# Dense features in free rows of z, one half matmul of layer 1 behind each group, and item copies on a fourth row group

**Trace summary.** The page is one execution under the profiler, slowest core; times in us unless marked ns, Lnnn a source line. Parts: engine busy times, 40 slices in busy tenths (PEclk is TensorE's granted clock), DMA queues, the critical chain, the costliest instruction groups (busy, mean ns, idle before and its releaser), DMA issues.

```text
span 203.8 us, 2970 instructions
## 1 busy us (share of the span) xinstructions
PE 176.9 (87%) x1216; PEld 58.2 (29%) x1216; DVE 142.4 (70%) x136; ACT 28.1 (14%) x39; POOL 116.0 (57%) x120
## 2 busy tenths in 40 slices
PE   0093987899889898889988999999999989999895
PEld 0030432233222121123322332423434323232440
DVE  0073899899499979978992989897866565754500
ACT  0057140200101110020001100111002111111413
POOL 3777877778777777777777777777122202204000
PEclk9999999999999999999999999999999999999999
DMA  5999995101000000000000000001000000000000
GB/s 185 377 376 363 349 404 142 16 13 18 13 13 15 13 16 13 16 13 13 13 13 16 14 15 13 16 13 13 3 2 0 0 0 3 0 0 0 3 0 0
DMA packets 7519, 12.75 MB, mean 63 GB/s; under 512 B 2929, under 2 KB 5681, under 8 KB 6994
## 3 DMA queue, kind: packets, MB, share of 16 engines
q1 hardware_dynamic: 3266, 9.01, 12.1%
q0 software_dynamic: 3456, 1.78, 5.3%
q10 hardware_dynamic: 784, 1.78, 2.5%
HBM read 12.56 MB, written 0.00 MB: 62 GB/s over the span
## 4 chain that ended last, share of the span: by engine, by line
PE 45%; POOL 38%; issue 12%; DMA 2%; ACT 1%
POOL rows_sb L310 38%; PE u_ps L550 16%; PE z_ps L564 13%; PE spare_ps L584 10%; PE u_ps L613 3%; PE u_ps L607 2%; DMA rows_sb<-in_tbl,ids_sb 1%; DMA ids_sb<-in_ids 1%; PE spare_ps L620 1%; PE u_ps L532 1%; ACT z_sb L383 1%; ACT y_sb L420 0%
## 5 line engine op out<-in xcount | busy, mean ns | idle before, releaser
L455 DVE TENSOR_TENSOR product_sb<-u_ps,e_sb 128x1024 f32<-128x1024 f32 x95 | 112.0, 1218 | 30.9 <-PE u_ps L550 30.9
L310 POOL DMA_INDIRECT rows_sb<-in_tbl,ids_sb x108 | 105.6, 978 | 35.4 <-issue 32.6
L550 PE MATMUL u_ps<-e_sb,w_sb 32*128 32x512 f32 (+2 forms) x380 | 65.1, 637 | 6.0 <-DVE product_sb L455 3.7
L564 PE MATMUL z_ps<-product_sb,summing_sb 128*32 128x512 f32 x380 | 50.9, 604 | 0.0
L322 POOL TENSOR_TENSOR partial_sb<-stage_sb,partial_sb 128x512 f32<-128x512 f32 x8 | 10.2, 1270 | 37.0 <-ACT stage_sb L368 37.0
L550 PEld LDWEIGHTS u_ps<-e_sb,w_sb 32*128 32x128 f32 (+2 forms) x380 | 19.0, 183 | 32.7 <-DVE product_sb L455 18.9
L584 PE MATMUL spare_ps<-z_sb,w_sb 128*128 128x256 f32 x80 | 25.5, 419 | 0.8 <-ACT z_sb L383 0.8
L441 DVE TENSOR_SCALAR one_hot_sb<-half_ids_sb,row_marks_sb 128x2048 bf16<-128x2048 f16 x26 | 18.3, 752 | 4.3 <-ACT half_ids_sb L362 3.4
L584 PEld LDWEIGHTS spare_ps<-z_sb,w_sb 128*128 128x128 f32 x80 | 12.6, 188 | 27.2 <-issue 23.4
L564 PEld LDWEIGHTS z_ps<-product_sb,summing_sb 128*32 128x32 f32 x380 | 7.6, 107 | 35.8 <-DVE product_sb L455 23.5
L496 PE MATMUL u_ps<-dense_sb,w_dense_sb 16*128 16x512 f32 x8 | 7.2, 1076 | 9.8 <-DMA b_sb<-in_b 9.8
(11 more groups left out here) (25 smaller groups left out, 45.7 us busy)
## 6 DMA issues: line engine op xcount, KB each, us to landing
rows_sb<-in_tbl,ids_sb POOLq DMA_INDIRECT x108, 2.3
w_sb<-in_w SPq DMA_DIRECT2D x1, 1536.0 KB, 6.8
w_sb<-in_short_ids SPq DMA_DIRECT2D x1, 1024.0 KB, 5.6
z_sb<-in_short_ids SPq DMA_DIRECT2D x1, 1024.0 KB, 8.1
table_sb<-in_set ACTq DMA_DIRECT2D x2, 512.0 KB, 10.0
product_sb<-in_short_ids SPq DMA_DIRECT2D x1, 1024.0 KB, 13.4
table_sb<-in_set ACTq DMA_DIRECT2D x1, 640.0 KB, 11.2
w_sb<-in_w_slabs SPq DMA_DIRECT2D x1, 640.0 KB, 11.5
```

The lines of the kernel that those rows point to most:

```text
L310: pool.indirect_dma_start(rows_sb[:, g, t, q, :], None, tables[k], bass.IndirectOffsetOnAxis(ap=ids_sb[:, t, k:k + 1], axis=0),).then_inc( ...
L455: dve.tensor_tensor(product_sb[:, k % PRODUCT_SLOTS], u_ps[:, ENTRY["unit", k] % RING], factor, ALU.mult).then_inc(multiplied, 1)
L550: last = nc.tensor.matmul(u_ps[:, ENTRY["unit", k] % RING, half, :], w_sb[row:row + rows, slab, :], e_sb[row:row + rows, n, :], start=True ...
L564: last = nc.tensor.matmul(z_ps[DIM * group:DIM * (group + 1), :], summing_sb[:, DIM - row:2 * DIM - row], product_sb[:, (t // 2) % PRODUCT ...
```

**Timings so far.**

| | before |
|---|---|
| median of 3 runs | 207.68 us (205.83 to 207.96) |
| the profiled execution's own time | 206.15 us |
| its span | 203.8 us |
| PE busy | 176.9 us (87%) |
| DVE busy | 142.4 us (70%) |
| POOL busy | 116.0 us (57%) |
| ACT busy | 28.1 us (14%) |
| chain that ended last | PE 45%, POOL 38%, issue 12%, DMA 2%, ACT 1% |

**Reference program.**

```python
def _L0_rec_ref(inputs, w):
    p = inputs[:, ROW, :]          # all 741 pairs i < j of the 39 items
    q = inputs[:, COL, :]
    return jnp.einsum('bpc,apc,bpa->bp', p, w, q)
e = jnp.stack([tbl_0[ids[:, 0]], ..., tbl_38[ids[:, 38]]], axis=1)   # 512 x 39 x 32
z = _L0_rec_ref(e, L0_rec_w)                                        # 512 x 741
h = jnp.concatenate([z, dense_ctx], axis=1)                         # 16 dense features: 757
h = jnp.maximum(h @ W_top1 + b_top1, 0.0)                           # 757 x 512
h = jnp.maximum(h @ W_top2 + b_top2, 0.0)                           # 512 x 256
y = h @ W_top3                                                      # 256 x 1
```

**Change tried.**

- The 16 dense features are copied into unused rows of the first and the last chunk of z by matmuls with a 0/1 matrix (`placing`), and their rows of the layer-1 weights go with those chunks. The four dense matmuls at the start and their four ScalarE moves are gone.
- ScalarE no longer waits for the dense matmuls before it halves the ids. The loads are issued in another order, and the activation table is loaded ahead.
- Each chunk of z but the last has its 8 half-batch matmuls of layer 1, one behind each group from the places in `FILL_FROM`; the last group takes three. Each result of a chunk leaves `spare_ps` by itself: four with the bias into `partial_sb`, sixteen into 12 slots in the tables' space, for GpSimd to add. VectorE adds none of them.
- In the last block every fourth tile reads a copy of its item that ScalarE has made on partitions 96 to 127. The tile of 128 rows stands in the first group instead of the last.

```diff
@@ -49,20 +49,24 @@
     tiles, groups, slabs = [], [], 0
     for n in range(BLOCKS):
         count = items_of(n)
-        block = []
+        at = QUAD * n
+        crossing, inner = [], []
         for m in range(n):
             for q in range(count):
-                pairs = {s: (QUAD * m + s, QUAD * n + q) for s in range(QUAD)}
-                block.append((m, n, DIM * q, DIM, slabs, pairs))
-            slabs += 1
-        at = QUAD * n
+                pairs = {s: (QUAD * m + s, at + q) for s in range(QUAD)}
+                crossing.append((m, n, DIM * q, DIM, False, slabs + m, pairs))
+        inside = [(0, {1: 0, 2: 0, 3: 1}), (2, {0: 3, 1: 2, 3: 2})] if n < LAST_BLOCK else [(0, {0: 2, 1: 0, 2: 1})]
+        for first, slots in inside:
+            rows = LANES // len(inside)
+            inner.append((n, n, DIM * first, rows, False, slabs + n, {s: (at + s, at + q) for s, q in slots.items()}))
         if n < LAST_BLOCK:
-            for first, inside in ((0, {1: 0, 2: 0, 3: 1}), (2, {0: 3, 1: 2, 3: 2})):
-                block.append((n, n, DIM * first, 2 * DIM, slabs, {s: (at + s, at + q) for s, q in inside.items()}))
+            block = crossing + inner
         else:
-            inside = {0: 2, 1: 0, 2: 1}
-            block.append((n, n, 0, LANES, slabs, {s: (at + s, at + q) for s, q in inside.items()}))
-        slabs += 1
+
+            late = [t if k % QUAD < QUAD - 1 else t[:2] + (DIM * LAST_ITEMS, DIM, True) + t[5:]
+                    for k, t in enumerate(crossing[:-LAST_ITEMS])]
+            block = crossing[-LAST_ITEMS:] + inner + late
+        slabs += n + 1
         units = [len(tiles) // 2 + k for k in range(len(block) // 2)]
         tiles += block
         groups.append([units[k:k + 2] for k in range(0, len(units), 2)])
...
-FILL_PARTS = [(6, 0, 1, (0, 1)), (8, 1, 2, (2, 3)), (9, 0, 1, (4,))]
+DENSE_CHUNKS = (0, Z_CHUNKS - 1)
+
+
+def dense_places():
+    used = {(z_place(t)[0], DIM * z_place(t)[1] + z_place(t)[2] + s) for t, tile in enumerate(TILES) for s in tile[6]}
+    free = {c: [row for row in range(LANES) if (c, row) not in used] for c in DENSE_CHUNKS}
+    first = [(DENSE_CHUNKS[0], row) for row in free[DENSE_CHUNKS[0]]][:DENSE // 2]
+    return first + [(DENSE_CHUNKS[1], row) for row in free[DENSE_CHUNKS[1]]][:DENSE - len(first)]
+
+
+DENSE_PLACES = dense_places()
+assert len(DENSE_PLACES) == DENSE
+
+
+FILL_FROM = [(4, 2), (5, 5), (7, 1), (8, 2), (9, 1)]
...
 def plan_fills():
     fills = {}
-    for part, (n, k, each, chunks) in enumerate(FILL_PARTS):
-        waiting = [("fill", part, m, c, half) for m in range(M1) for c in chunks for half in range(HALVES)]
-        while waiting:
-            taken = fills.setdefault((n, k), [])
-            taken += waiting[:each]
-            del waiting[:each]
-            k += 1
-            if k == len(GROUPS[n]) and n < LAST_BLOCK:
-                n, k = n + 1, 0
+    for c, (n, k) in enumerate(FILL_FROM):
+        for m in range(M1):
+            for half in range(HALVES):
+                fills.setdefault((n, k), []).append(("fill", m, c, half))
+                if (n, k) != (LAST_BLOCK, len(GROUPS[LAST_BLOCK]) - 1):
+                    n, k = (n, k + 1) if k + 1 < len(GROUPS[n]) else (n + 1, 0)
     return fills
...
-    group(LAST_BLOCK, len(GROUPS[LAST_BLOCK]))
...
-def last_of_part(step):
-    return step[0] == "fill" and step[3] == FILL_PARTS[step[1]][3][-1] and step[4] == HALVES - 1
+def ends_part(step):
+    return step[0] == "fill" and step[3] == HALVES - 1
 
 
 HOT_SLOTS = 4
 HOTS_AHEAD = 3
 SPLIT_AT = 4
-STAGE_SLOTS = 2
+STAGE_SLOTS = 12
...
+        def stage(k):
+
+            slot = k % STAGE_SLOTS
+            tensor = (table_sb, rest_sb)[2 * slot // STAGE_SLOTS]
+            at = BATCH * (slot % (STAGE_SLOTS // 2))
+            return tensor[:, at:at + BATCH]
...
-            staged = 0
             pool.wait_ge(partials_kept, M1)
-            for step in STEPS:
-                if last_of_part(step) and step[1]:
-                    m = step[2]
-                    pool.wait_ge(parts_staged, staged + 1)
-                    if staged >= M1:
-                        pool.wait_ge(parts_added, staged - M1 + 1)
-                    pool.tensor_tensor(partial_sb[:, m, :], stage_sb[:, staged % STAGE_SLOTS, :],
-                                       partial_sb[:, m, :], ALU.add).then_inc(parts_added, 1)
-                    staged += 1
+            for k in range(PARTS - M1):
+                m = k % M1
+                pool.wait_ge(parts_staged, k + 1)
+                if k >= M1:
+                    pool.wait_ge(parts_added, k - M1 + 1)
+                pool.tensor_tensor(partial_sb[:, m, :], stage(k), partial_sb[:, m, :], ALU.add).then_inc(parts_added, 1)
...
-            for s in range(2):
-                load_short_ids(s)
-            for n in range(2):
-                load_w(n)
+            load_short_ids(0)
+            load_short_ids(1)
+            load_w(0)
+            load_w(1)
             sp.dma_start(identity_sb[:], identity).then_inc(identity_loaded, 16)
+            load_w(2)
+            load_short_ids(2)
             sp.dma_start(summing_sb[:], summing).then_inc(summing_loaded, 16)
-            for s in range(2, len(LOOK_BLOCKS)):
-                load_short_ids(s)
-            for n in range(2, 6):
+            for n in range(3, 6):
                 load_w(n)
             sp.wait_ge(ids_halved, 1)
             sp.dma_start(w1_sb[:], w1).then_inc(w1_loaded, 16)
             for n in range(6, BLOCKS):
                 load_w(n)
...
-            def stage_part(staged):
-                act.wait_ge(partials_made, M1 + staged + 1)
-                if staged >= STAGE_SLOTS:
-                    act.wait_ge(parts_added, staged - STAGE_SLOTS + 1)
-                act.activation(stage_sb[:, staged % STAGE_SLOTS, :], spare_ps[:], ACT.Copy).then_inc(parts_staged, 1)
+            def keep_part(m, c):
+                act.wait_ge(partials_made, M1 * c + m + 1)
+                if c == 0:
+                    act.wait_ge(tail_loaded, TAIL_LOADS)
+                    act.activation(partial_sb[:, m, :], spare_ps[:], ACT.Identity,
+                                   bias=b1_sb[:, m:m + 1]).then_inc(partials_kept, 1)
+                    return
+                k = M1 * (c - 1) + m
+                if k >= STAGE_SLOTS:
+                    act.wait_ge(parts_added, k - STAGE_SLOTS + 1)
+                act.activation(stage(k), spare_ps[:], ACT.Copy).then_inc(parts_staged, 1)
+
+            def copy_last(q):
+                act.wait_ge(blocks_kept, BLOCKS)
+                act.activation(copies_sb[DIM * LAST_ITEMS:LANES, q, :], e_sb[DIM * q:DIM * (q + 1), LAST_BLOCK, :],
+                               ACT.Copy).then_inc(copies_kept, 1)
...
+            act.dma_start(table_words(table_sb, 0), set_tables[0]).then_inc(tables_loaded[0], 16)
+            act.dma_start(row_marks_sb[:], row_marks).then_inc(marks_loaded, 16)
             act.dma_start(dense_sb[:], dense_t).then_inc(dense_loaded, 16)
-            act.dma_start(w1_dense_sb[:], w1_dense).then_inc(dense_loaded, 16)
-            act.dma_start(b1_sb[:], b1).then_inc(dense_loaded, 16)
-            for s in range(2):
+            act.dma_start(placing_sb[:], placing).then_inc(dense_loaded, 16)
+            for s in range(1, len(LOOK_BLOCKS)):
                 act.dma_start(table_words(table_sb, s), set_tables[s]).then_inc(tables_loaded[s], 16)
-            act.dma_start(row_marks_sb[:], row_marks).then_inc(marks_loaded, 16)
-            for s in range(2, len(LOOK_BLOCKS)):
-                act.dma_start(table_words(table_sb, s), set_tables[s]).then_inc(tables_loaded[s], 16)
-            act.wait_ge(dense_loaded, DENSE_LOADS)
-            for m in range(M1):
-                act.wait_ge(dense_made, m + 1)
-                act.activation(partial_sb[:, m, :], dense_ps[m], ACT.Identity,
-                               bias=b1_sb[:, m:m + 1]).then_inc(dense_kept, 1)
+            act.preload_act_table(ACT.Relu)
             for s in range(2):
                 halve_ids(s)
-            staged = 0
             for step in STEPS:
                 if step[0] == "look" and step[2] == 0 and 1 <= step[1] < len(LOOK_BLOCKS) - 1:
                     halve_ids(step[1] + 1)
-                elif last_of_part(step) and step[1]:
-                    stage_part(staged)
-                    staged += 1
+                elif ends_part(step):
+                    keep_part(step[1], step[2])
                 elif step[0] in ("keep", "turn"):
                     keep_block(step[1])
+                    if step[1] == LAST_BLOCK:
+                        for q in range(LAST_ITEMS):
+                            copy_last(q)
                 elif step[0] == "sum" and step[1] in Z_LAST_ROUND:
                     keep_z(Z_LAST_ROUND.index(step[1]))
-            act.wait_ge(tail_loaded, TAIL_LOADS)
...
-            def keep_partial(m):
-                dve.wait_ge(partials_made, m + 1)
```

(107 more changed lines are left out.)

**Outcome.** Run time went down by 2.9%.

The changed kernel takes 201.07 us (median of 4 runs, 200.95 to 201.26) against 207.28 us of the kernel before (median of 4, 205.83 to 207.96; the 207.68 us above is the median of the first three). The ratio is 0.971, with a 95% interval of 0.9655 to 0.9766.

A forecast was written before the change was run, and what follows sets the result against it. Gathers bound the kernel up to 107.88 us, TensorE after; 3.7 + 0.9 + 4.2 - 0.2 - 0.5 - 0.5 = 7.6 us off 207.7 gives about 200; predicted 199.8 us, range 197.0 to 202.8.

The forecast's parts named there:

- The head is hidden: Ahead of block 7's transpose: what is won on the mask stage's 3.41 us wait should vanish in the gather wait; counted as nothing.
- The diff leaves the gathers alone: Up to 107.88 us GpSimd's gathers set the pace; the change does not touch them, so no gain or loss there.
- The strongest way to slower: Earlier layer-1 weight loads stretch each of 80 gathers ahead of block 7 by 0.15 us: 12 us more, 212; slower 0.03.
- Half matmuls spread out: Blocks 7 and 8: seven groups drop one of two (3.1 us), the first both (0.5), block 7 one (0.1); together 3.7.
- The wait for z: First group of block 9, the last: 4.39 us against 3.53 later; the excess 0.86 waits for chunk 4; 0.9 won.
- The copies: Block 9: eight contractions per group fall from 1.91 to 1.07 us; five later groups save 4.2 us.
- The second dense placing: An added cost of 0.5 us, set against the savings in block 9.
- The end: End of block 9: three half matmuls with one exposed copy, some 1.4 us more; shorter last contraction wins 0.9.

**Why the prediction held in range and direction, and which step failed.**

The forecast was 199.8 us with a range of 197.0 to 202.8; measured were 201.07. The gain is 6.2 us between the medians where about 8 were forecast. That the time came so near is partly luck: the forecast left out a delay of 2.6 us, but the medians differ by 1.5 us more than the spans of the two profiled executions. Had they differed by the spans' 4.7 us alone, the time would have been 202.6 us, just inside the range.

**The main cause.** The kernel is faster because TensorE's sequence behind the transpose of block 7 is 7.3 us shorter (88.6 instead of 95.9 us), and 2.6 us of that are lost because the gathers that this transpose waits for start late: the spans differ by 4.7 us (203.8 and 199.1). Two parts of the change carry the gain. Each was undone alone in the changed kernel: the copies of the last block's items on a fourth row group (partitions 96 to 127) were worth 5.0 us between block 7 and the end, and the new places of the layer-1 half matmuls 3.3. Against them stands the second placing of dense features with 1.0, and 5.0 and 3.3 less 1.0 give the 7.3.

**The head is hidden: right.** The prediction counted nothing for the earlier masks, as TensorE waited 1.74 us for a gather ahead of block 7. With nothing changed in the kernel before but the ids halved ahead of the dense moves, the masks began 3.9 us earlier and it took 205.67 instead of 206.04 us.

**"The diff leaves the gathers alone": this step failed.** It leaves their instructions alone, but puts a 512 KB table load at the head of ScalarE's queue, issued at 0.73 us, next to the 54 KB of ids that every gather needs, issued at 0.74 on SyncE's. The ids took 4.0 us to land instead of 2.2, the first gather 1.72 us instead of 1.09, and block 7's transpose came at 110.52 instead of 107.88. With only the three small loads put back ahead of that table load, it came at 107.63 and the kernel took 197.96 us (0.9574 of the kernel before beside it, where the changed kernel had 0.971), the best of this study. The Trainium skill, DMA: Bandwidth & Descriptors, section "Issuing engines are not separate DMA queues", says that DMAs from the scalar, sync and gpsimd engines end on the same 16 DMA engines and interleave with each other. By that rule a first place on one queue does not protect a load from what another queue issues; the landing times here agree: 4.0, 4.4, 4.1 and 4.0 us in the four traces with the table load first, 2.2, 2.1 and 2.2 in the three without. The eightieth gather started at 107.06 to 109.46 us in those four and at 104.57 to 105.47 in these three. So the late start is no chance of one execution, though some of its size is: the way from the second gather to the eightieth took between 100.0 and 102.0 us. The same load order put into the kernel before cost 1.4 us by the ratio (0.4 to 2.4), which confirms the direction; why it was less than 2.6 is not explained.

**The strongest way to slower: it did not happen.** The prediction feared that earlier layer-1 weight loads would stretch each gather by 0.15 us. The 0.15 us were not drawn from a row. In the changed kernel that load was issued at 9.58 us instead of 19.55, and from the second gather to the eightieth it took 101.0 us, where the kernel before took 100.9. With nothing but the ids halved earlier in the kernel before, the load was issued at 8.20 us and block 7's transpose came at 107.15 us, not later than before.

**Half matmuls spread out: right, in size too.** The prediction had one half matmul of layer 1 behind each group of block 8 instead of two. Forecast were 3.7 us from blocks 7 and 8, measured 3.77 (0.17 and 3.60). They work because nine of the forty were moved ahead of block 7's transpose, into time in which TensorE would wait for gathers, and because one behind a group costs 0.63 us and a second 0.43 more. The wait for z at the head of the last block went too: its first group went from 4.39 to 3.74 us, as forecast.

**The copies: right.** The prediction said that the last block's four concurrent tiles had only three row groups, and that copies of items on the fourth would bring a group's contractions from 1.91 to 1.07 us. They took 1.07. With four tiles on three row groups in the changed kernel they took 1.91 again.

**The second dense placing: sized at 0.5 us, it took 0.99.** The prediction names no row for the 0.5. A sum takes 1.00 us for eight records, and half of that for a placing of four matmuls would be wrong: the profile has two records for each of these 32-bit matmuls (380 records for the sums of 190 tiles), so the eight records of a sum are four instructions, and the placing is four instructions as well. The price is that of the whole sum. So the five groups behind the first gave 3.2 us instead of 3.7.

**The end: nearly right.** Three half matmuls with one exposed copy between them and a shorter contraction: +0.5 forecast, +0.34 measured. The contraction gave 1.05 us (2.12 to 1.07) instead of 0.9, the rest cost the 1.4 that was forecast.

Without the gathers' delay the forecast of 7.6 us stands against 7.34.

**What to carry to other kernels.**

Ask which load starts the longest chain of a kernel, here 54 KB of ids ahead of 108 gathers at 1.25 to 1.3 us each, and keep large loads of all queues behind it, not only those of its own. Where an engine must wait in one stretch and sets the pace in the next, move work into the first stretch; what is won ahead of the wait itself was worth 0.4 us of 3.9 here. Count the row groups of concurrent small matmuls: here a group's contractions took 1.91 us on three and 1.07 on four, and a copy on ScalarE, which was busy for 14% of the time, supplied the missing one.

**What the runs showed of the hardware.**

A wait of TensorE for a gather can cost more than itself, as its clock may fall. In the changed kernel TensorE waited 2.17 us ahead of block 5's transpose at 70.53 us; the stretches before and after, as busy time and granted clock (stretch, its length, PE busy and records, clock, DMA share, GB/s):

```profile
66.00:70.00 4.00, 2.36 (x18) 1.00 0.10 15
70.00:72.00 2.00, 1.47 (x8) 0.85 0.08 8
72.00:74.00 2.00, 2.00 (x12) 0.50 0.13 16
74.00:76.00 2.00, 2.00 (x14) 0.80 0.09 12
76.00:80.00 4.00, 4.00 (x34) 1.00 0.09 14
```

From 72 to 74 us the granted clock is 0.50, the lower level of 1.2 GHz instead of 2.4, and eight sum records took 1.94 us instead of 1.06. The Trainium skill, TensorE: Matmul & The Clock Gate, section "What's actually happening", names these two levels, the lower one for an idle engine; the trace agrees, as the fall came right behind the wait. In the same run waits of 1.67 and 1.44 us brought no fall. In the changed kernel with the small loads put ahead of the table load one of 1.78 did, and in the kernel before one of 1.74 did not. The fall was not on the path in the changed kernel, because the next transpose waited 1.67 us for its gather all the same. With the ids halved first in the kernel before it ate most of the slack: TensorE waited 3.08 us ahead of block 6 instead of 0.92, the twelve matmul records behind the transpose took 3.54 us instead of 2.20, and the wait ahead of block 7 shrank to 0.57 us. In that run an earlier head lengthened one wait, the clock fell, and part of the time was given back ahead of the next gather. In two traces the fall came onto the path: in the changed kernel without the fourth row group TensorE waited 3.22 us ahead of block 6, the granted clock was 0.50 from 90 to 94 us, and block 7's transpose waited for no gather; in the kernel before with the table load first it was the same after 4.38 us.
